# Score operands filled with zeros to 125 and 128 rows, rotary work moved one half-step sooner, one norm eight half-steps later

**Profiler page.** The page is one execution under the profiler, slowest core; times in us unless marked ns, Lnnn a source line. Parts: engine busy times, 40 slices in busy tenths (PEclk is TensorE's granted clock), DMA queues, the critical chain, the costliest instruction groups (busy, mean ns, idle before and its releaser), DMA issues. The chain is left out here.

```text
span 539.8 us, 7933 instructions
## 1 busy us (share of the span) xinstructions
PE 498.2 (92%) x2901; PEld 237.9 (44%) x2903; DVE 382.9 (71%) x993; ACT 225.1 (42%) x302; POOL 95.8 (18%) x98
## 2 busy tenths in 40 slices
PE   8899999999899999998997997999999999988872
PEld 3333233334222343332435565556556656635561
DVE  4399888878845789879646888786577657645554
ACT  2306757675734466655781222322323132223110
POOL 3570337015610001000100001000011001202020
PEclk9999999999955799999998998999999899879756
DMA  5844442221320133310105213111211100000000
GB/s 151 261 145 145 112 158 101 67 64 53 110 89 7 62 109 103 107 28 21 15 9 118 78 40 78 59 40 58 66 53 40 40 19 1 20 1 0 21 16 23
DMA packets 24878, 36.31 MB, mean 67 GB/s; under 512 B 2684, under 2 KB 16258, under 8 KB 24834
## 3 DMA queue, kind: packets, MB, share of 16 engines
q1 hardware_dynamic: 24840, 35.81, 22.5%
HBM read 24.07 MB, written 11.53 MB: 66 GB/s over the span
## 5 line engine op out<-in xcount | busy, mean ns | idle before, releaser
L1079 DVE TENSOR_REDUCE negmax<-psum 128x1 f32<-128x512 f32 x256 | 170.4, 688 | 48.0 <-PE psum L508 47.8
L792 ACT ACTIVATE probs<-psum 128x1024 f32<-128x1024 f32 x128 | 128.3, 1022 | 70.6 <-PE psum L524 68.3
L508 PE MATMUL psum<-KS,QS 72*128 72x512 bf16 x256 | 104.8, 409 | 8.2 <-DVE negmax L1079 4.8
L543 PE MATMUL psum<-probs,VA 128*32 128x256 f32 x1024 | 85.4, 411 | 0.4 <-ACT probs L792 0.4
L524 PE MATMUL psum<-QS,KS 75*128 75x512 bf16 x256 | 81.1, 401 | 0.1
L771 PE MATMUL psum<-xT,late 128*128 128x512 f32 x144 | 73.0, 632 | 0.0
L508 PEld LDWEIGHTS psum<-KS,QS 72*128 72x128 bf16 x256 | 25.4, 99 | 89.3 <-DVE negmax L1079 47.7
L441 POOL TENSOR_SCALAR var<-mv 128x4 f32<-128x4 f32 x16 | 4.3, 268 | 282.0 <-DVE mv L979 282.0
L902 ACT ACTIVATE QS<-psum 128x512 f32<-128x512 f32 x36 | 21.5, 597 | 66.8 <-PE psum L771 66.8
L758 PE MATMUL psum<-late,QS 128*128 128x128 f32 x288 | 41.8, 290 | 5.4 <-DVE QS L943 2.8
L1239 DVE SCALAR_TENSOR_TENSOR QS<-QS,psum 128x512 f32<-128x512 f32 x36 | 24.6, 682 | 27.6 <-ACT QS L902 27.6
(11 more groups left out here) (145 smaller groups left out, 578.1 us busy)
## 6 DMA issues: line engine op xcount, KB each, us to landing
stack_dram<-parts SPq DMA_DIRECT2D x24, 384.0 KB, 3.1
cw<-w_dram SPq DMA_DIRECT2D x32, 256.0 KB, 3.2
KS<-stack_dram SPq DMA_DIRECT2D x16, 288.0 KB
QS<-stack_dram SPq DMA_DIRECT2D x16, 288.0 KB
late<-in_late SPq DMA_DIRECT2D x8, 346.5 KB, 4.4
res<-in_x SPq DMA_DIRECT2D x4, 256.0 KB, 3.4
w_dram<-wT SPq DMA_DIRECT2D x4, 256.0 KB, 4.4
out_y<-KS SPq DMA_DIRECT2D x4, 256.0 KB, 2.2
```

Source lines behind the costliest of these rows:

```text
L508: mm(sm_bank(u)[:, :], QS[b % 2][0:KROW, h, qt * P:(qt + 1) * P], KS[b % 2][0:KROW, h, :], start=True, stop=True).then_inc(sm_full, 1)
L543: last_ = mm(ps[6][32 * j:32 * j + 32, q], VA[b % 2][:, kt, h, :], probs[:, n % 2, j, q], start=(kt == 0 and half == 0), stop=(kt == NT - ...
L792: fn(probs[:, n % 2, 2 * hf:2 * hf + 2, :], psum[:, 2 * hf:2 * hf + 2, :], ACT.Exp, scale=float(DH) ** -0.5).then_inc(exp_done, 1)
L1079: V.tensor_reduce(out=negmax[:, G % 4, i:i + 1], in_=sm_bank(u)[:, :], axis=X, op=ALU.max, negate=True).then_inc(sm_free, 1)
```

**Timings so far.**

- median of three runs: 543.28 us (540.18 to 544.19)
- profiled execution, its own time: 541.6 us
- its span: 539.8 us
- TensorE busy: 498.2 us (92%)
- VectorE busy: 382.9 us (71%)
- ScalarE busy: 225.1 us (42%)
- GpSimd busy: 95.8 us (18%)
- L508, scores for the maxima, 256 multiplies: 104.8 us, mean 409 ns
- L524, scores, 256 multiplies: 81.1 us, mean 401 ns
- L1079, maxima, 256 reductions: 170.4 us, mean 688 ns

**Task.**

```python
# layer 0: softmax attention, 16 heads of 8, with rotary q and k
q = q * cos + rotate_half(q) * sin
k = k * cos + rotate_half(k) * sin
attn = softmax(einsum('bhqd,bhkd->bhqk', q, k) * scale)
out = einsum('bhqk,bhkd->bhqd', attn, v) @ W_out + b_out
x = layernorm(x + out)
# layer 0: 16 experts of 64, grouped top-4 routing, and a shared expert
x = layernorm(x + moe(x))
# layer 1: linear attention, features elu(x @ R) + 1
x = layernorm(x + linear_attention(x))
# layer 1: a dense layer with 8 low-rank experts, top 2
x = layernorm(x + lora_ffn(x))
```

**Patch.**

`KROW`, the row at which the three maxima rows (and the ones) begin, goes from 72 to 125, so L508 multiplies 125 rows and L524 128. The stack that is loaded keeps its 72 rows (`SROW`); rows 72 to 124 stay zero. The upper 64 partitions of all four buffers are filled with zeros once at the start: three by GpSimd, one by VectorE. The loads of ones and of the first stacks wait for these fills. In the slots, the rotary multiplies of TensorE with their GpSimd work go from half-steps 8 and 18 to 7 and 16, the splits from 16 and 24 to 14 and 22, the stores from 20-22 and 28-30 to 18-20 and 26-28. The norm of batch 0 goes from half-step 20 to 28 of batch 1, and the transpose behind it from 24 to 30.

```diff
@@ -18,7 +18,8 @@
 HG = 4
 NG = H // HG
 GROUPS = NB * NG
-KROW = 72
+KROW = 125
+SROW = 72
 AHEAD = 2 * HG * NT + 4
 START = HG * NT + 10
 E0, F0, EP = 16, 64, 8
@@ -124,7 +125,7 @@
         x_ld, rope_ld, table_ld, early_ld, late0_ld, late_ld, ones_ld, init_pool, init_dve, vsum_done = (
             sem(n) for n in ("x_ld", "rope_ld", "table_ld", "early_ld", "late0_ld", "late_ld", "ones_ld", "init_pool",
                              "init_dve", "vsum_done"))
-        warm_set = sem("warm_set")
+        warm_set, pad_pool, pad_dve = (sem(n) for n in ("warm_set", "pad_pool", "pad_dve"))
         res_ld = [sem(f"res_ld{b}") for b in range(NB)]
         sm_full, sm_free, s_full, exp_done, pv_done, o_evac = (
             sem(n) for n in ("sm_full", "sm_free", "s_full", "exp_done", "pv_done", "o_evac"))
@@ -187,18 +188,18 @@
                         slots[w + at + i].append(("load", b + 1, 2 * g + i))
                 slots[w + 13].append(("val", b + 1, 0))
             if b + 2 < NB:
-                for m, at in ((0, 8), (2, 18)):
+                for m, at in ((0, 7), (2, 16)):
                     slots[w + at].append(("rope", b + 2, m))
 
-                slots[w + 16].append(("split", b + 2, 0))
-                slots[w + 24].append(("split", b + 2, 1))
-                for m, at in enumerate((20, 21, 22, 28, 29, 30)):
+                slots[w + 14].append(("split", b + 2, 0))
+                slots[w + 22].append(("split", b + 2, 1))
+                for m, at in enumerate((18, 19, 20, 26, 27, 28)):
                     slots[w + at].append(("store", b + 2, m))
             slots[w + 11].append(("res", b, 0))
             if b:
                 for i, at in enumerate((1, 3, 5, 9)):
                     slots[w + at].append(("heads", b - 1, i))
-                for kind, at in (("attnT", 12), ("proj", 14), ("dev", 17), ("norm", 20), ("resT", 24)):
+                for kind, at in (("attnT", 12), ("proj", 14), ("dev", 17), ("norm", 28 if b == 1 else 20), ("resT", 30 if b == 1 else 24)):
                     slots[w + at].append((kind, b - 1, 0))
         slots[10].append(("late", 0, 0))
         for j in range(LATE_PIECES):
@@ -323,10 +324,15 @@
             def load_stack(b, g, i):
 
                 sp.wait_ge(parts_st[i], 48 * (b + 1))
+                if b < 2 and g == 0:
+                    if i:
+                        sp.wait_ge(*((pad_pool, 3) if b else (pad_dve, 1)))
+                    else:
+                        sp.wait_ge(pad_pool, b + 1)
                 if b >= 2:
                     sp.wait_ge(s_full, 32 * (b - 2) + 8 * (g + 1))
                 h0, h1 = HG * g, HG * (g + 1)
-                sp.dma_start((KS, QS)[i][b % 2][0:KROW, h0:h1, :], stack_dram[b, i, :, h0:h1, :])\
+                sp.dma_start((KS, QS)[i][b % 2][0:SROW, h0:h1, :], stack_dram[b, i, :, h0:h1, :])\
                     .then_inc(qk_ld[b % 2][g], 16)
 
             def load_max(G):
@@ -366,6 +372,7 @@
 
             sp.dma_start(identb[:, :], identb_in).then_inc(identb_ld, 16)
             for i in range(2):
+                sp.wait_ge(pad_pool, i + 1)
                 sp.dma_start(KS[i][KROW:KROW + 3, :, :], ones_in).then_inc(ones_ld, 16)
             for p in range(3):
                 for i in range(2):
@@ -469,6 +476,10 @@
             link(nc.gpsimd.memset(minus_half[:, :], -0.5))
 
             nc.gpsimd.memset(warm_in[:, :], 0.0).then_inc(warm_set, 1)
+            pool.wait_ge(warm_set, 1)
+            for i, v in enumerate((B0, B1)):
+                nc.gpsimd.memset(v[P // 2:P, :], 0.0).then_inc(pad_pool, 1)
+                pool.wait_ge(pad_pool, i + 1)
             for i in range(2):
                 link(nc.gpsimd.memset(VA[i][:, :, :, DH + 1:], 0.0))
                 nc.gpsimd.memset(VA[i][:, :, :, DH:DH + 1], 1.0).then_inc(init_pool, 1)
@@ -476,6 +487,8 @@
             link(nc.gpsimd.memset(onesb[:, :], 1.0))
             nc.gpsimd.memset(VK[:, :, :, :], 1.0).then_inc(init_pool, 1)
             pool.wait_ge(init_pool, 3)
+            nc.gpsimd.memset(A1[P // 2:P, :], 0.0).then_inc(pad_pool, 1)
+            pool.wait_ge(pad_pool, 3)
             pool.wait_ge(table_ld, 16)
             for i in range(2):
                 beside_pool("rope", 1, 2 * i)
@@ -1197,6 +1210,8 @@
                     routing.append(lora_gates(a))
 
             V.memset(minus1[:, :], -1.0).then_inc(init_dve, 1)
+            V.memset(A0[P // 2:P, :], 0.0).then_inc(pad_dve, 1)
+            dve.wait_ge(pad_dve, 1)
             dve.wait_ge(table_ld, 16)
             for i in range(2):
                 for m in (2 * i, 2 * i + 1):
```

**Forecast.** The prediction took TensorE, at a clock fallen to 1.2 GHz, to bound the kernel where the change acts. Its sum: 543.3 - 12.4 for the shorter low stretch + 0.5 for a later start, about 531.5 us, between 525 and 543 us.

**Effect.** Change in run time: -2.6%.

The changed kernel took 528.0 us (median of four runs, 526.3 to 529.0) against 541.7 us for the kernel before (four runs, 539.5 to 544.2): a ratio of 0.9742, interval 0.9685 to 0.9799. The profiled execution has a span of 525.8 us against 539.8.

What follows compares the result with a forecast made beforehand.

Steps and rivals of the forecast that it cites:

- TensorE's clock as the bound: Attention stage, 148 to 182 us: TensorE bounds the kernel only because its clock has fallen to 0.50; gone, 14.4 us.
- Rows at work help the clock to rise: Score multiplies: filling 125 or 128 rows should shorten the low stretch, if rows at work raise the clock; no row showed it.
- The size: 148 to 182 us: 22 score multiplies at 1.13 per us would take 19.6 us, so a dip gone gives 14.4 us.
- Two small terms: Attention stage and start: a dip of 5 us left takes about 2 us back; later loads of ones may cost 0.5 us.
- The moves as a second way to the gain: Stall at 142 to 147 us: taking the norm away from the rotary work should shorten the low stretch by removing its trigger.
- The rival: Clock falls anyway at this or another stall: another 14 us, fills delay the start by 2, about 558 us; slower 0.07.
- The milder rival: Low stretch at half clock only moves elsewhere, for no change in time; within 1% 0.18.

**Why the prediction was right, and where a step of it missed.**

**The main cause.** The kernel before lost some 14 us in its profiled execution to a stretch at half clock. The change makes such stretches short because its score multiplies fill 125 and 128 rows: TensorE gets its 2.4 GHz back within some 5 us after a stall, where with 72 and 75 rows it worked on at 1.2 GHz for tens of microseconds. This is shown by two kernels with the same order of work that differ in the rows alone. Both idle for some 2 us near 61 us, and in one profiled execution of each the granted clock then falls to 0.50. With full rows it is back at 0.98 in the window from 66 to 68 us; with 72 and 75 rows it is at 0.50 until 175 us, though TensorE is busy for 64.4 of the last 65 us. With a pause of about 10 us made on purpose, full rows had the clock back 5 us after the work went on, and all four runs took 539.1 to 539.5 us. None of the 24 executions with full rows and no added pause took more than 530.8 us; of 34 of the kernel before, run beside the experiments, 25 took more than 531. Rows and fills alone, without any move, took 526.0 us (ten runs, 520.2 to 527.7) against 540.5 us for the kernel before (21 runs, 520.1 to 571.2); the whole change with 72 and 75 rows put back took 537.0 us (five runs, 530.3 to 588.1).

The profiled execution of the changed kernel doesn't show this by itself, as its clock never fell in the attention stage: the stall at 142 to 147 us is gone from it with the norm, and the one at 60 to 64 us left the clock at 1.00.

The Trainium skill, "TensorE: Matmul & The Clock Gate", section "What's actually happening", says that the low clock is the default and that activity releases it, by how busy the engine has been, and names the two levels, 1.2 and 2.4 GHz. The trace agrees on the levels, 0.50 and 1.00. But an engine that was busy nearly all the time by the profile was not released for 110 us, so that the busy time of the profile doesn't tell here whether the clock comes back.

**TensorE's clock as the bound: right.** The prediction read a stretch at half clock from 148 to 182 us, with TensorE busy throughout, as the thing to win. In it 22 of the score multiplies ran; now 40 run in the same 34 us.

**Rows at work help the clock to rise: right, but a guess.** The prediction said itself that no row of the trace before showed it. The kernels above do.

**The size: right, with luck in it.** It took 14.4 us for a stretch that is gone, from the rate of the score multiplies on both sides of it. The last exponential now starts at 265.4 us instead of 280.0, 14.6 us sooner, and what follows takes 260.4 us instead of 259.8. It forecast 531.5 us; the kernel took 528.0. But it took the stretch for a fixed part of the kernel, and it isn't one: the four executions of the kernel before in this comparison all took 539.5 to 544.2 us, where 12 of the 34 others took 531.5 us or less and the longest 571.3. Beside one set of 13 of them, with a median of 533.1 us, the changed kernel took 528.6 us, a gain of 4.5 us.

**Two small terms: too dear.** About 2 us were set aside for a remaining dip, and 0.5 us for a later start. The profiled execution has no dip in the attention stage, though two other profiled executions with full rows had one of some 4 us. The start is not later: the first exponential is at 39.6 us, against 40.0. The fills were estimated at 3.7 us each and take 3.5; they end at 16.6 us, ahead of GpSimd's first rotary operation at 18.54 us.

**The moves as a second way to the gain: this step missed in part.** The prediction said that either part, the full rows or the norm taken away from the rotary work, should shorten the low stretch by itself, the second by removing its trigger. The norm did make the stall at 142 to 147 us: with the norm alone moved, TensorE is busy for all of the 10 us from 140 to 150 us. That kernel took 527.8 us (ten runs, 522.8 to 537.8), at the median as little as full rows do. But the trigger wasn't the only one: four of its ten executions took 536 to 538 us, and in the profile of one of them the clock is at 0.50 from 220 to 250 us, behind a stall that the kernel before has as well (TensorE busy for 3.08 of 4 us in both) and passed at 1.00 in its profile. The rotary work moved as well undoes this: with norm and rotary work both moved and 72 and 75 rows the kernel took 537.0 us, and with the rotary work alone moved 552.7 us (four runs, 542.5 to 555.8). It puts GpSimd's rotary operations on top of VectorE's split of the maxima, where two casts of 128x16 take 1.09 and 1.12 us instead of 0.16 and 0.17; TensorE is then busy for 1.79 of the 4 us from 60 to 64 us. The clock fell behind this stall in three of the five profiles that have it. The Trainium skill, "SBUF — State Buffer", section "Who interferes with whom", says that casts can contend with GpSimd for a shared pair of ports, where "the other fully blocks". The trace agrees: two rotary operations take 2.64 us together from 59.78 us on, some 1.3 us each, and the casts end at 61.08 and 62.44 us, about when each of the two does. With full rows the moves together bring nothing: 528.6 us (ten runs) with them, 526.0 us (ten runs, beside other runs of the kernel before) without.

**The rival** was that the clock falls anyway, at a stall that the moves make, and stays low, for 558 us. Its first half came true in a profiled execution of the changed kernel, at just such a stall; its second half is what full rows prevent. With 72 and 75 rows and all moves it is real: two of five runs took 577.7 and 588.1 us. The milder rival, that the low stretch only moves, is what the profile with the norm alone moved shows.

**What stays open.** Whether the rows of the maxima or of the scores would do alone, and how many rows are needed, wasn't tried. Nor is it known what brought the clock back in the end where the rows were few: in two profiles it rose 1 to 3 us behind four float32 multiplies of 128x128, which fill all rows, but others of that form earlier in the same low stretches brought nothing. Nor is it shown whether full rows also keep the clock from falling at a stall. The 2.6 us between the changed kernel and rows with fills alone aren't settled either: the two medians come from different sets of runs, and in the profiles of the first comparison and of rows with fills alone the last exponential starts at 265.4 and 263.9 us, while the rest, which no part of the change touches, takes 260.4 and 254.4.

**What to carry to other kernels.**

Run a kernel more than four times before its time is taken for fixed; this one ran from 520.1 to 571.3 us. Look at the granted clock beside the busy share: an engine that is "busy" 15 of 15 us can be at half its clock. Where a matmul fills part of the rows and its kernel has stalls of a microsecond or two, rows of zeros cost nothing here in the multiply itself (381 ns with 72 and with 125 rows) and brought the clock back within about 5 us. Taking stalls away one by one is the less sure cure: moving the norm paid, but left other stalls at which the clock fell, and moving the rotary work made a new one. Check what the other engines do in the slots that it goes to.

**What the runs showed of the hardware that was not expected.**

- Continuous work doesn't always bring the clock back: where the score multiplies had 72 and 75 rows it stayed at 0.50 for 110 us, with TensorE busy for 64.4 of the last 65 us. Other multiplies ran among them that do fill 128 rows, those by the values (128x32) and some float32 ones of 128x128.
- Rows of zeros brought it back within some 5 us of the fall or of the end of the pause, in three places of two profiles: nothing but zeros was added to the operands.
- The same stall doesn't always lower the clock. At 60 to 64 us TensorE was busy for 1.8 us in two executions of the changed kernel, one with the clock at 1.00 all through, the other down to 0.50.
- The clock can fall after the work has gone on: in the kernel with the moves and 72 and 75 rows TensorE went on at 62.4 us, the granted clock was 1.00 from 62 to 64 us, and its mean 0.55 from 64 to 66 us.
- A cast of 128x16 on VectorE took 1.1 us instead of 0.17 beside a GpSimd operation on 128x512.
